# Cross-attention and a routed expert stage on one core: the pieces of an attention period laid out anew, half of the heads multiplied by the values in plain float32, and the opening reordered

## What was changed

**Units.** Even units (0, 2, 4, 6) keep the split into `phi` and `plo`; all four subtractions of a block now run on DVE, none on POOL. Odd units get one exponential, in float32, into the new tile `pn`, and no subtraction. In `times_v` an odd unit's heads take one matmul each in plain float32: `pn` (78 x 128) stationary, `v32` (a float32 copy of the values, 16 columns, 32 of zeros and the sum's column) moving. POOL builds `v32` in the opening.

**Order of a period.** On PE: scores_t 0, turn_xn, times_v 0, scores_t 1, scores 0, project_q, scores_t 2, scores 1, scores_t 3, times_v 1, scores 2, scores_t 4, scores 3, scores_t 5, turn_x2, scores_t 6, turn_max, turn_o, logits, positions, scores_t 7, project_o. The other engines' orders follow: ACT copies xT ahead of unit 1, copies x2T behind unit 5, and copies mT behind unit 6; DVE has the block's own four subtractions inside its period, the last of them ahead of `route`, so none is left over for the next period.

**Opening.** Block 2 of q is projected there too, so period 0 has no front. DVE sums the context before it normalizes block 0; POOL clears `kst` and `mmx` before `norm1(0)`; PE transposes Wq ahead of the biases, and projects q of a block as soon as its transpose is copied, ahead of the weights that come later. The four score groups of block 0 use the banks SC and ST in turn, so that two can be under way. `clear_rows` goes out in periods 1 and 2.

```diff
         qs = at_("qs", [SK, QB, NP, GT], F32R)
-        phi = at_("phi", [KV, 2, NH, GT], F16)
-        plo = at_("plo", [KV, 2, NH, GT], F16)
-        pf = at_("pf", [KV, 4, 2 * GT])
+        v32 = at_("v32", [KV, NB, NS, 2, VW])
+        phi = at_("phi", [KV, 2, NS, 2 * GT], F16)
+        plo = at_("plo", [KV, 2, NS, 2 * GT], F16)
+        pf = at_("pf", [KV, 2, 2 * GT])
+        pn = at_("pn", [KV, 2, NS, 2 * GT])
...
+            g.memset(v32[:], 0.0).then_inc(S["v32_step"], 1)
+            pool.wait_ge(S["v32_step"], 1)
+            g.tensor_copy(v32[:, :, :, :, 3 * DH:VW], bscale[0:KV].unsqueeze(1).unsqueeze(1).to_broadcast([KV, NB, 2 * NS, 1])
+                          .rearrange("p b (j s) a -> p b j s a", s=2)).then_inc(S["v32_step"], 1)
...
+            pool.wait_ge(S["vf_ready"], 1)
+            for b in range(NB):
+                g.tensor_copy(v32[:, b, :, :, 0:DH],
+                              vf[:, b * D:(b + 1) * D].rearrange("p (j s d) -> p j s d", s=4, d=DH)[:, :, 2:4, :]
+                              ).then_inc(S["v32_step"], 1)
...
-                hs = slice(2 * q, 2 * q + 2)
                 src = ps[0:KV, ST + q % 2, :]
-                a.activation(phi[:, m % 2, hs, :], src.rearrange("p (h t) -> p h t", h=2), ACT.Exp)
-                if u >= 4:
-                    if q % 4 == POOL_LO:
-                        act.wait_ge(S["lo_pool"], lo_pool_count(u - 4))
-                    else:
-                        act.wait_ge(S["lo_dve"], lo_dve_count(u - 4))
-                a.activation(pf[:, u % 4, :], src, ACT.Exp).then_inc(S["exp_done"], 1)
+                if q % 2:
+                    a.activation(pn[:, m % 2, q // 2, :], src, ACT.Exp).then_inc(S["exp_done"], 1)
+                    return
+                v_ = NS * m + q // 2
+                a.activation(phi[:, m % 2, q // 2, :], src, ACT.Exp)
+                if v_ >= 2:
+                    act.wait_ge(S["lo_ready"], v_ - 1)
+                a.activation(pf[:, v_ % 2, :], src, ACT.Exp).then_inc(S["exp_done"], 1)
...
-            def rest_p(m, q):
-
-                u = NG * m + q
-                dve.wait_ge(S["exp_done"], u + 1)
-                if m >= 2 and q == 0:
+            def rest_p(m, j):
+
+                dve.wait_ge(S["exp_done"], NG * m + 2 * j + 1)
+                if m >= 2 and j == 0:
                     dve.wait_ge(S["pv_ready"], 2 * (m - 1))
-                hs = slice(2 * q, 2 * q + 2)
-                v.tensor_tensor(plo[:, m % 2, hs, :], pf[:, u % 4, :].rearrange("p (h t) -> p h t", h=2),
-                                phi[:, m % 2, hs, :], ALU.subtract).then_inc(S["lo_dve"], 1)
+                v.tensor_tensor(plo[:, m % 2, j, :], pf[:, j % 2, :], phi[:, m % 2, j, :],
+                                ALU.subtract).then_inc(S["lo_ready"], 1)
...
-                    pe.wait_ge(S["lo_dve"], lo_dve_count(NG * m + 7))
-                    pe.wait_ge(S["lo_pool"], lo_pool_count(NG * m + 7))
+                    pe.wait_ge(S["exp_done"], NG * (m + 1))
+                    pe.wait_ge(S["lo_ready"], NS * (m + 1))
                 if k > 0:
                     pe.wait_ge(S["norm_step"], 2 * k)
                 b = m // MPB
                 pv = ps[:, PV:PV + 2, :].rearrange("p b c -> p (b c)").rearrange("p (h c) -> p h c", h=NH)
-                ts = slice(t * P, (t + 1) * P)
                 for h in range(NH):
-                    T.matmul(pv[:, h, 0:VW], phi[:, m % 2, h, ts], vcat[:, b, h, :], start=True, stop=False)
-                    ins = T.matmul(pv[:, h, 0:VW], plo[:, m % 2, h, ts], vcat[:, b, h, :], start=False, stop=True)
+                    q, at0 = h // 2, (h % 2) * GT + t * P
+                    dst, j = pv[:, h, 0:VW], q // 2
+                    if q % 2:
+                        ins = T.matmul(dst, pn[:, m % 2, j, at0:at0 + P], v32[:, b, j, h % 2, :], start=True, stop=True)
+                    else:
+                        T.matmul(dst, phi[:, m % 2, j, at0:at0 + P], vcat[:, b, h, :], start=True, stop=False)
+                        ins = T.matmul(dst, plo[:, m % 2, j, at0:at0 + P], vcat[:, b, h, :], start=False, stop=True)
                 ins.then_inc(S["pv_ready"], 1)
 
...
-            def scores(m, p):
+            def scores(m, p, bank_no=SC, before_=1):
...
-                if PAIRS * m + p > 0:
-                    pe.wait_ge(S["max_ready"], PAIRS * m + p)
-                for t in range(G):
-                    dst = ps[:, SC + t, 0:4 * KV]
+                if PAIRS * m + p >= before_:
+                    pe.wait_ge(S["max_ready"], PAIRS * m + p + 1 - before_)
...
                 if units:
                     scores_t(i, 0)
                 if front:
                     turn_xn(f)
+                if i == 1:
+                    pe.wait_ge(S["v32_step"], 2 + NB)
+                if tail:
+                    times_v(w, 0)
+                if units:
+                    scores_t(i, 1)
                 if nxt:
                     scores(i + 1, 0)
-                if units:
-                    scores_t(i, 1)
-                if tail:
-                    times_v(w, 0)
-                if nxt:
-                    scores(i + 1, 1)
                 if front:
                     project_q(f)
                 if units:
                     scores_t(i, 2)
                 if nxt:
-                    scores(i + 1, 2)
+                    scores(i + 1, 1)
+                if units:
+                    scores_t(i, 3)
                 if tail:
                     times_v(w, 1)
+                if nxt:
+                    scores(i + 1, 2)
                 if units:
-                    scores_t(i, 3)
+                    scores_t(i, 4)
                 if nxt:
                     scores(i + 1, 3)
                 if units:
-                    scores_t(i, 4)
+                    scores_t(i, 5)
                 if slots:
                     turn_x2(n)
                 if units:
-                    scores_t(i, 5)
+                    scores_t(i, 6)
                 if nxt:
                     turn_max(i + 1)
+                if tail:
+                    turn_o(w)
                 if i == 0:
                     pe.wait_ge(S["wr_loaded"], 16)
                     pe.wait_ge(S["bo_ready"], 1)
@@ -1412,14 +1409,10 @@
                     logits(n)
                     if n >= 1 and i < NM:
                         positions(n - 1)
-                if tail:
-                    turn_o(w)
                 if units:
-                    scores_t(i, 6)
+                    scores_t(i, 7)
                 if tail:
...
```

More of the change, by code:

```diff
@@ L865, in rest_q, with maximum @@
                 ins.then_inc(S["q_rest"], 1)
-            def maximum(m, p):
+            def maximum(m, p, bank_no=SC):
                 dve.wait_ge(S["a_ready"], PAIRS * m + p + 1)
@@ L981, in rest, with v_rest @@
                                 ALU.subtract).then_inc(S["w_rest"], 1)
+            def v_rest(i):
+                dve.wait_ge(S["vpart_step"], 2 * i + 2)
+                whole = vview(vrest[:, 0, :]) if i else vview(vf[:])
+                for b in range(NB):
+                    ins = v.tensor_tensor(vview(vrest[:, i, :])[:, b], whole[:, b], vpart(i)[:, b], ALU.subtract)
+                ins.then_inc(S["vpart_step"], 1)
             stats1(0)
-            normal1(0)
             dve.wait_ge(S["c_copied"], 1)
             v.tensor_reduce(cT[:, :, :, NK:KV], cT[:, :, :, 0:NK], AX.X, ALU.add).then_inc(S["c_summed"], 1)
+            normal1(0)
             dve.wait_ge(S["k_projected"], 1)
@@ L1041, in _ @@
                                    op0=ALU.mult, op1=ALU.add).then_inc(S["bo_step"], 1)
-            maximum(0, 3)
-            split_max(0)
             dve.wait_ge(S["bo_step"], 6)
@@ L1046, in _ @@
                                    op0=ALU.mult, op1=ALU.add).then_inc(S["bo_ready"], 1)
-            stats1(2)
             for i in range(NM + 2):
                 f, w, n = i + 2, i - 1, i - 2
-                units, nxt, front, tail, slots = i < NM, i + 1 < NM, f < NM, 0 <= w < NM, n >= 0
-                if tail:
-                    rest_p(w, 7)
+                units, nxt, front, tail, slots = i < NM, i + 1 < NM, 3 <= f < NM, 0 <= w < NM, n >= 0
                 if slots and i >= NM:
@@ L1058, in _ @@
                     stats2(n)
-                if nxt:
-                    maximum(i + 1, 0)
                 if units:
@@ L1063, in _ @@
                 if nxt:
-                    maximum(i + 1, 1)
+                    maximum(i + 1, 0)
                 if tail:
                     sum_o(w, 0)
-                if units:
-                    rest_p(i, 1)
                 if nxt:
-                    maximum(i + 1, 2)
+                    maximum(i + 1, 1)
                 if tail:
@@ L1077, in _ @@
                 if nxt:
+                    maximum(i + 1, 2)
+                if tail:
+                    sum_o(w, 1)
+                if nxt:
                     maximum(i + 1, 3)
                     split_max(i + 1)
```

(33 more changed lines are left out.)

115 lines of the change are left out of this document (48 added, 67 removed).

## The computation

```python
x = x + xattn(layernorm(x), ctx, ctx, mask)        # q from x; k, v from ctx
#   scores = q k^T / 4 ; where mask == 0: -1e9 ; softmax over the 77 rows ; times v ; @ Wo.T + bo
x = x + ffn(layernorm(x))
#   logits = x @ w_router ; softmax ; the best two of 8 experts, gates scaled to sum to 1
#   each expert takes at most C = 768 tokens in token order (a running count gives the slot)
#   h = relu(x @ w1[e] + b1[e]) ; y = h @ w2[e] + b2[e] ; sum over both experts, times the gate
```

## Baseline

| | us |
|---|---|
| median of 3 runs (lowest, highest) | 602.11 (600.32, 602.76) |
| the profiled execution, whole | 603.83 |
| its span | 602.1 |
| PE, DVE, ACT, POOL busy in the span | 477.6, 300.0, 282.5, 256.0 |
| attention stage (first matmul of the expert stage at) | 302.52 |
| mean granted clock of PE | 0.825 |

### Its profile

How to read it: one execution, slowest core, us unless ns; L and a number is a source line. 1 busy time by engine, 2 the same in 40 slices (tenths; PEclk the granted TensorE clock), 3 DMA queues, 4 the chain that set the end, 5 groups by cost and what they waited for, 6 DMA issues and landing times.

```text
span 602.1 us, 10305 instructions
## 1 busy us (share of the span) xinstructions
PE 477.6 (79%) x3757; PEld 437.8 (73%) x3757; DVE 300.0 (50%) x593; ACT 282.5 (47%) x539; POOL 256.0 (43%) x378
## 2 busy tenths in 40 slices
PE   3648287786877787753089999999999999999990
PEld 3536275665656565542079999999999999999990
DVE  4654272746657463363025546465564645565431
ACT  2314243435545343441057656664765766476430
POOL 4412313225463617365531446253744536365441
PEclk9767676777978756555579999999999999999995
DMA  8644987313133302014332314253432514321110
GB/s 248 166 108 136 257 242 207 95 45 106 36 113 117 87 2 70 10 54 140 117 96 81 110 52 157 66 160 110 134 115 60 170 57 153 100 62 57 47 37 9
DMA packets 51768, 63.07 MB, mean 105 GB/s; under 512 B 7515, under 2 KB 46474, under 8 KB 51598
## 3 DMA queue, kind: packets, MB, share of 16 engines
q1 hardware_dynamic: 36118, 41.10, 23.1%
q0 software_dynamic: 6144, 12.64, 6.3%
q10 hardware_dynamic: 9464, 8.79, 5.0%
HBM read 40.97 MB, written 25.72 MB: 111 GB/s over the span
## 4 chain that ended last, share of the span: by engine, by line
PE 68%; DMA 7%; ACT 7%; DVE 7%; issue 6%; POOL 3%; SPq 1%; POOLq 0%; DVEq 0%; ACTq 0%
PE ps L1165 15%; PE ps L1163 15%; PE ps L1164 15%; PE ps L1285 5%; PE ps L1200 4%; DMA q_by_head<-ql 3%; ACT pf L674 2%; PE ps L1432 2%; DMA qs<-q_by_head 2%; PE ps L1178 2%; PE ps L1246 2%; DMA expert_in<-rows,sidx 2%; PE ps L1303 2%; PE ps L1247 2%; PE ps L1224 2%
## 5 line engine op out<-in xcount | busy, mean ns | idle before, releaser
L795 ACT ACTIVATE hf<-ps,bcol 128x256 f32<-128x256 f32 x192 | 80.0, 468 | 96.6 <-PE ps L1165 96.6
L1163 PE MATMUL ps<-wh,hh 128*128 128x256 f32 x384 | 109.7, 286 | 0.0
L1163 PE MATMUL ps<-xTh,wh 128*128 128x256 f32 x384 | 108.7, 283 | 0.0
L1165 PE MATMUL ps<-xTh,wl 128*128 128x256 f32 x384 | 108.5, 283 | 0.0
L1164 PE MATMUL ps<-xTl,wh 128*128 128x256 f32 x384 | 108.4, 282 | 0.0
L1165 PE MATMUL ps<-wh,hl 128*128 128x256 f32 x384 | 107.9, 281 | 0.0
L1164 PE MATMUL ps<-wl,hh 128*128 128x256 f32 x384 | 107.9, 281 | 0.0
L1114 DVE TENSOR_TENSOR hl<-hf,hh 128x512 fp32r<-128x512 f32 x96 | 66.7, 694 | 77.6 <-ACT hh L801 77.6
L668 ACT ACTIVATE phi<-ps 78x512 f16<-78x512 f32 x64 | 37.9, 592 | 122.3 <-PE ps L1247 122.1
L577 POOL DMA_INDIRECT out<-yb,ctok x48 | 51.6, 1075 | 92.3 <-DVE yb L1129 82.0
L569 POOL DMA_INDIRECT acc<-out,ctok x48 | 71.7, 1495 | 36.7 <-issue 18.8
(11 more groups left out here) (158 smaller groups left out, 878.3 us busy)
## 6 DMA issues: line engine op xcount, KB each, us to landing
wraw<-in_L_ffn_w SPq DMA_DIRECT2D x16, 1024.0 KB, 5.5
expert_in<-zrow ACTq DMA_DIRECT2D x6, 1032.0 KB, 6.9
xc<-expert_in SPq DMA_DIRECT2D x24, 258.0 KB, 2.8
qs<-q_by_head SPq DMA_DIRECT2D x8, 768.0 KB, 5.6
q_by_head<-qh SPq DMA_DIRECT2D x16, 256.0 KB, 2.5
q_by_head<-ql SPq DMA_DIRECT2D x8, 256.0 KB, 2.9
out<-xs SPq DMA_DIRECT2D x4, 512.0 KB, 3.2
xs<-in_x ACTq DMA_DIRECT2D x1, 1536.0 KB, 11.8
```

Of the source, the lines that this page charges most:

```text
L795: ins = a.activation(hf[:, i % 2, s * CH:(s + 1) * CH], ps[:, i, s * CH:(s + 1) * CH], ACT.Relu, bias=bcol[:, bass.ds(at(e * MT + 2 * i + ...
L1163: T.matmul(dst, sh, mh, start=first, stop=False)
L1165: return T.matmul(dst, sl, mh, start=False, stop=last)
```

## A guess before measuring

No engine full; a chain of hand-overs was taken to bound the attention stage. 603.8 -3 -7.7 -14.2 -5.7 -21.7 +1 = 552.5 us; the profiled execution being 1.7 us above the median, forecast 551 us, range 534 to 580.

## On the chip

The kernel now needs 7.4% less time.

The changed kernel takes **563.69 us** (median of 4 runs, 555.09 to 568.66); the kernel before took 602.43 us in the same group. The ratio is 0.926 (95% interval 0.916 to 0.936), so it is faster by 7.4%. Some executions fall into a slower state, at a lower clock (568.66 and 567.99 us here), and the ratio leaves these out (means of 557.24 and 601.73 us stay), so that it is not the ratio of the two medians. Forecast were 551 us and a range of 534 to 580. The profiled execution of after took 559.39 us, its span is 557.6 us.

What follows compares the result with a forecast made beforehand.

Steps and rivals of the forecast that it cites:

- Opening: First 42.60 us: keys some 3 us earlier, added work about 2 to 3 us; taken as -3, between -6 and +2.
- The 12 us: Period 0: without its front it was to last 12 us (10 to 15) instead of 19.68, a term of -7.7.
- a 22 us period just hides them: Periods 1 and 2: the 13.8 us of q's store and load fit behind a 22 us period, 3 us to spare.
- the 45.5 of the forecast: Periods 1 and 2 together: forecast at 22.5 us (-14.2) and 23 us (-5.7).
- The price of float32: Value product, periods 3 to 7: 0.26 us a float32 head at full clock, 0.46 at half; +3 us a period taken.
- the estimate of 0.43 us at either clock: Value product: alternative float32 price a head from weight loads, +6 us a period, total some 15 us higher.
- A period cannot be shorter than this ring: Periods 3 to 7: a ring through all engines, logits to logits, put at 20.0 us as a lower bound.
- POOL's part: The ring's stretch from copied logits to norm2 of the next block: 14.85 us less 1.15, put at 13.7.
- Rival 2: Periods 3 to 7: PE stays at full clock and fills, 19 us a period, program 535 us; chance 0.11.
- The forecast's own sum: Periods 3 to 7: PE work 18.3 us plus 3 of waits, 21.3; 21.5 us a period taken, -21.7 in all.
- the wait of 1.46 us ahead of `turn_x2`: Periods 3 to 7: PE's idle time for ACT's normalized rows, said to stay or grow.
- mostly beside `norm2`: Drain: last value products 6 us longer, mostly beside norm2 of POOL; so +1, between 0 and +4.

Runs made afterwards that it cites:

- e5: The changed kernel with the normalization, turn and projection of q of block 2 put back into period 0: 564.91 us, 0.932 of the time before.
- c0: The changed kernel itself timed once more, as the measure for the other runs: 562.81 us, 0.925 of the time before.
- e1: The changed kernel with its float32 product alone taken back, all eight units split into two fp16 products: 562.85 us, 0.926 of the time before.
- e6: The changed kernel with block 3's statistics early and the zero fills in periods 0 and 1: 565.06 us, 0.931 of the time before.
- f1: The changed kernel with block 3's statistics early, five of six zero fills in period 0, weight and b2 loads later: 557.82 us, 0.920 of the time before.
- e2: The changed kernel with odd heads multiplied once in fp16 instead of float32, low half left out: 554.49 us, 0.915 of the time before.
- e3: The changed kernel with two of the four indirect scatters of each block left out: 553.29 us, 0.910 of the time before.
- h1: The changed kernel with f1's moves, e4's unread matmuls (more in period 7 and drain), later weight copies, two scatter-index buffers: 548.72 us, 0.908 of the time before.
- e7: The kernel before with the float32 product alone added, old order and front kept: 606.30 us, 1.000 of the time before.
- e4: The changed kernel with five unread matmuls a period, 2 ahead of the turn of x2, 3 ahead of the logits: 558.64 us, 0.921 of the time before.
- e8: The changed kernel with two drain moves, attention-output copy ahead of weight copies, turn_x2 ahead of block 7's second value product: 566.54 us, 0.925 of the time before.

## Looking back

### Why the prediction was right, and where it was not

**Opening.** -1.4 for -3. e5 measures its added work: 3.7 us for block 2, where 2 to 3 were put. The rest went as forecast or better: the keys' projection starts 4.5 us earlier (7.66 for 12.19 us), where 3 were put. Block 2's projection stands ahead of block 0's scores and takes that back (they start at 33.52 for 31.36).

**Period 0.** -5.1 for -7.7. The 12 us were right at a higher clock: between ACT's edges c0's period 0 takes 10.73 us at 0.84, the first profile's 13.44 at 0.50, and that of before 18.51 at 0.72. But the reason was half wrong. The front's leaving period 0 is worth 3.7 us, and the opening pays them back (e5). What else period 0 gained is not the float32 product's (11.62 us without it, in e1). The order of its pieces, the zero fills' leaving and the clock are left for it, and no run separates them; with fills back in it, it takes 12.99 us at 0.57 (e6) and 15.25 (f1).

**Periods 1 and 2.** -15.8 for -19.9 together (-16.9 between the same edges). The wait of the earlier trace rows went, as forecast. The step that failed is "a 22 us period just hides them", in two places. Block 3 is normalized late, behind statistics that DVE gets to after three subtractions (2.79 us of PE, not in the sum), and the bounce shares the DMA engines with fills and weights; e6 removes the first and runs into the second with 6.6 us. With both out of the way, in f1, the two periods take 44.33 us, under the 45.5 of the forecast.

**Periods 3 to 7.** -25.5 for -21.7 (-24.4 between the same edges): nearly the size, though a step fell. The price of float32 was right: at 0.23 us a head against 0.05 for a pair (the working took 0.04), it makes +2.9 us a period, and +3 was put. At half clock a head takes 0.44 us, so the estimate of 0.43 us at either clock fits the half clock only. The step that fell is "A period cannot be shorter than this ring", put at 20.0 us. Where the ring is tight (each engine in it waits only for the one before), it takes less. In c0, in the period without a front, ACT waits for POOL's bias and then works without a pause up to the copied maxima, behind which the next logits start (PE's timeline, then ACT's, then PE's):

```profile
165.55 1.03 PE L1290 MATMUL ps<-wr,x2T 128*128 128x8 f32 x8 [0.69 <-issue]
...
179.12 1.52 ACT L678 ACTIVATE rows<-xs,nbias,rstd 128x512 f32<-128x512 f32 x2 [2.70 <-POOL nbias L470]
...
184.03 1.03 PE L1290 MATMUL ps<-wr,x2T 128*128 128x8 f32 x8 [0.69 <-issue]
```

That is 18.5 us from logits to logits; in e2, in a period with a front, it is 19.3. The mis-sized term is POOL's part, from the copied logits to the bias: 12.5 and 13.3 us, put at 13.7. (The 17.95 us of one period of after are taken at ACT's edge; the logits there lie 19.55 us apart.) Nor does the ring set most of these periods: e3 takes 2.6 us out of it in each and moves four of them by 2.0 us at most. What sets them in the changed kernel is in the main PE's work, 18 to 20 us at full clock, plus its half-clock stretches. The ring stands close behind, as ACT's waits in e2 show. Rival 2's condition (full clock, 19 us) is what single periods of after have; it lacked a reason for the clock to stay up, and h1's fills gave one. The forecast's own sum, 18.3 us of work on PE and 3 of waits, came out near 20.7 us a period partly by luck. The work was right: in h1 PE is busy 19.0 us a period at full clock, 1.1 of them fills. But the wait of 1.46 us ahead of `turn_x2` went from all periods but the last, and half-clock stretches, which the sum did not have, took some of its place.

**The sign of the float32 product.** The working charged it +3 us a period and credited the relieved engines with almost nothing; by e1 and e7 both sides come to zero in the program. Taking PE work away (e1, e2) left longer pauses, and with them went a lower clock (0.83 and 0.86 for 0.90); filling the pauses (e4, h1) went with a higher one. In e2 the ring takes part, too. A sum that adds PE time at a fixed clock can't see this.

**Drain.** +3.3 for +1, inside its bounds. The step "mostly beside `norm2`" failed: the value products run at half clock (1.06 us for two float32 heads and two pairs), and they lie on the chain. The rows for `turn_x2` are done at 216.84 us, and it starts at 218.73, behind the products:

```profile
218.73 1.08 PE L1161 MATMUL ps<-identf,rows 128*128 128x128 f32 x4
```

Seen from the start of the drain that is 3.3 us later than before (9.73 for 6.40), the whole of what the drain lost: 1.9 us behind the products, and the rest because the rows themselves come later (7.84 for 6.32). Moving `turn_x2` ahead of the products did not win it back (e8). What period 7 and the drain hang on as well, the scatters, showed in e3 with 8.9 us.

### What to carry to other kernels

Where the granted clock moves with an engine's pauses, as here, price a change by the pauses that it makes or fills, not only by the work that it adds: removing 5 to 10 us of matmul work bought nothing in periods 3 to 6 here, and adding 1.1 us a period of dead matmuls held them at full clock (e4). The program as a whole gained only when that went together with the moves of f1 (h1). Before a ring through several engines is called a lower bound, cut one of its steps and see whether the period moves; and look again when other work has gone, for a ring that was hidden can come out (e2). A stall removed early is worth only what the next transfer in line leaves of it: move both, or neither.

### What the runs showed of the hardware

In these traces the clock did not always fall at a pause, nor come back when the pauses ended. In e4 a 1.57 us pause ended at 112.40, PE was then busy without a gap for 6.6 us at 1.00, and the next stretch, with one pause of 0.45 us (to 120.41), ran at 0.68:

```profile
112.40:119.00 6.60, 6.60 (x63) 6.32 (x63) 4.45 (x8) 3.50 (x7) 0.00 (x0) 1.00 0.06 20
119.60:122.00 2.40, 1.95 (x13) 1.65 (x11) 1.94 (x4) 1.08 (x2) 0.00 (x0) 0.68 0.76 263
```

In f1 PE stayed at 1.2 GHz for 10 us with 9.95 us of them busy, and hardly more after it:

```profile
168.00:178.00 10.00, 9.95 (x60) 9.24 (x60) 4.68 (x11) 3.20 (x7) 4.54 (x8) 0.50 0.15 54
178.00:188.00 10.00, 9.83 (x61) 8.71 (x60) 4.27 (x9) 4.44 (x9) 0.00 (x0) 0.59 0.00 1
```

What ends such a stretch stays open; no run was made for it. That periods with fills in the pauses ahead of `turn_x2` and the logits ran at full clock is shown (e4, h1); which of the two places is needed was not tried.
